# Packed tile numbers, later weight halves and twelve row buffers in a convolution and expert kernel

### What does this kernel compute?

```python
x = x + conv_attention(layernorm_over_channels(x))   # x: (8, 128, 16, 16)
t = tokens(x)                                        # 2048 tokens of 128 channels
# conv_attention: qkv = 1x1 conv; agg = 1x1 grouped conv of a 5x5 depthwise conv of qkv;
#   per head of 16: relu(q), relu(k), linear attention with a row of ones in v;
#   1x1 projection; batch norm
probs = softmax(h @ W_g)                             # h = layernorm(t), 8 experts
top_w, top_idx = top_k(probs, 2)
y = gelu(h @ w1[e] + b1[e]) @ w2[e] + b2[e]          # for the two chosen experts, 128 -> 512 -> 128
x = from_tokens(t + sum over the two of top_w * y)
```

### What does the change do?

SyncE reads one table once, with row and expert packed in one number, and unpacks it by division and remainder; before, it read two tables six tiles at a time inside the loop. Rows get twelve buffers in place of six, loaded up to nine tiles ahead, and `meta` becomes a view of the row buffer. The raw w1 and w2 get buffers of their own; w2 is loaded later, into the space of `ar_kv`. VectorE's lower halves of both weights, and ScalarE's upper halves of w2, stand after the tables. The batch norm's bias is added to `xch` by ScalarE, `scales(0)` stands before the search for the indices, and two groups of GpSimd's and VectorE's instructions stand in another order.

```diff
+UX = 12
+EARLY = 9
-        xs = [ar_t(ROW) for _ in range(U)]
-        meta = [ar_t(2) for _ in range(U)]
+        rows = rr[0].rearrange("p t c -> p (t c)")
+        xs = [rows[:, u * ROW:(u + 1) * ROW] for u in range(UX)]
+        meta = [a[:, C:ROW] for a in xs]
...
@@ SyncE
-            load_tables(0)
-            sp.wait_ge(s_wl, 2 * E)
+            for t in range(0, TILES, LOADED):
+                held.extend(nc.values_load_multi_w_load_instructions(
+                    rtab[0:1, t:min(t + LOADED, TILES)], engines=[mybir.EngineType.SP], ...
+            def load_rows(t):
+                sp.dma_start(xs[t % UX], rows_d[bass.ds(held[t] // E, P), :]).then_inc(s_xl[t % UX], 16)
+            def load_w1(t):
+                sp.dma_start(w1t[t % U], w1p[:, bass.ds(held[t] % E * (2 * F), 2 * F)]).then_inc(s_w1t[t % U], 16)
+            sp.wait_ge(s_wl, E)
             sp.wait_ge(s_q1, CH)
...
-                sp.wait_ge(s_fT, t - U + 1)
-                sp.wait_ge(s_meta, t - U + 1)
-                sp.dma_start(xs[u], rows_d[bass.ds(row, P), :]).then_inc(s_xl[u], 16)
                 sp.wait_ge(s_L1, t - U + 1)
-                sp.dma_start(w1t[u], w1p[:, bass.ds(expert * (2 * F), 2 * F)]).then_inc(s_w1t[u], 16)
-            for t in range(U, TILES):
-                if t % U == 0:
-                    load_tables(t)
-                load(t, t % U)
+                load_w1(t)
+                r = t + EARLY - U
+                if r < TILES:
+                    if r >= UX:
+                        sp.wait_ge(s_ysc[(r - UX) % U], 16 * ((r - UX) // U + 1))
+                    load_rows(r)
@@ GpSimd
-            toeplitz(4)
             for k in range(E // 2):
                 w1_less_row(k)
+            toeplitz(4)
             toeplitz(5)
...
-                nc.gpsimd.tensor_copy(meta[u].bitcast(U32), xs[u][:, C:ROW].bitcast(U32)).then_inc(s_meta, 1)
@@ ScalarE
-            for k in range(E):
-                w2_hi(k)
             kv1_out(0)
             for k in range(E // 2):
                 w1_hi(k)
+            root(slice(NT, SC), s_bnr, 1, s_bnd)
             kv1_out(1)
-            root(slice(NT, SC), s_bnr, 1, s_bnd)
+            nc.scalar.activation(xch, xch, ACT.Identity, bias=bns[:, 1:2]).then_inc(s_xcb, 1)
...
                 copy(gt[:, c * CN:(c + 1) * CN], ps[6 + c % 2][0:E, :]).then_inc(s_gc, 1)
+            for k in range(E):
+                w2_hi(k)
@@ VectorE
-            for k in range(E // 2):
-                w2_lo(k)
             back1(5)
-            for k in range(E // 2, E):
-                w2_lo(k)
...
-            for k in range(E // 2):
-                w1_lo(k)
...
-            link(v.tensor_scalar(xch, xch, bns[:, 1:2], None, ALU.add))
             back1(10)
-            for k in range(E // 2, E):
-                w1_lo(k)
+            for n in range(4):
+                mask(1, n)
             back1(11)
...
-            v.tensor_scalar(rtab[:], tabs[:, 1], float(DUMMY + (SPARE - 1) * P), None, ALU.min).then_inc(s_tab, 1)
+            link(v.tensor_scalar(tabs[:, 1], tabs[:, 1], float(DUMMY + (SPARE - 1) * P), float(E), ALU.min, ALU.mult))
+            v.tensor_tensor(rtab[:], tabs[:, 1], tabs[:, 0], ALU.add).then_inc(s_tab, 1)
+            for k in range(E):
+                w1_lo(k)
...
             v.tensor_scalar(b2s[0:E, :], b2s[0:E, :], S * S, None, ALU.mult).then_inc(s_b2s, 1)
+            for k in range(E):
+                w2_lo(k)
```

More of the change, by code:

```diff
@@ L151, in build @@
         w2v = w2p[:].rearrange("p (k s h) -> p k s h", s=2, h=C)
-        wraw = sb("wraw", E * F)
+        w1raw = sb("w1raw", E * F)
         b2s = sb("b2s", C)
@@ L163, in build @@
         ar_kv.again()
-        gt = ar_kv(NTOK)[0:E]
+        w2raw = ar_kv(E * F)
         rt = sb("rt", 512 + K * NT * E)
@@ L199, in build @@
         q1 = ar_x(NTOK)
+        gt = q1[0:E]
         tabf = ar_x(2 * TAB * (E + 1))
@@ L253, in build @@
         s_band = [sem(f"band_loaded{i}") for i in range(2)]
-        s_w1raw, s_w2raw = [sem(f"w1_loaded{i}") for i in range(2)], sem("w2_loaded")
+        s_w1raw, s_w2raw = sem("w1_loaded"), sem("w2_loaded")
         s_row, s_w1s = sem("row0_spread"), sem("w1_less_row0")
@@ L259, in build @@
         s_pads = sem("pads_zero")
-        s_bnr, s_bnd = sem("bn_var"), sem("bn_std")
+        s_bnr, s_bnd, s_bns, s_xcb = sem("bn_var"), sem("bn_std"), sem("bn_scale"), sem("xch_plus_bias")
         s_ve, s_sd, s_rs = sem("ln_var"), sem("ln_std"), sem("ln_rstd")
@@ L276, in build @@
         s_sc, s_tab = sem("rows_scattered"), sem("tables_ready")
-        s_xl = [sem(f"tile_loaded{u}") for u in range(U)]
+        s_xl = [sem(f"tile_loaded{u}") for u in range(UX)]
         s_w1t = [sem(f"tile_weights_loaded{u}") for u in range(U)]
-        s_fT, s_fxh, s_fxl, s_L1, s_ge1, s_fhh, s_fhl, s_L2, s_y, s_meta = (sem("ffn_" + n) for n in (
-            "x_transposed", "x_hi", "x_lo", "up_done", "gelu_done", "h_hi", "h_lo", "down_done", "y_ready", "meta_kept"))
+        s_fT, s_fxh, s_fxl, s_L1, s_ge1, s_fhh, s_fhl, s_L2, s_y = (sem("ffn_" + n) for n in (
+            "x_transposed", "x_hi", "x_lo", "up_done", "gelu_done", "h_hi", "h_lo", "down_done", "y_ready"))
         s_ysc = [sem(f"y_scattered{u}") for u in range(U)]
@@ L284, in build @@
         s_yt, s_res, s_out = sem("y_transposed"), sem("result_ready"), sem("out_stored")
-        s_taken = sem("y_taken")
         s_chain = sem("vector_chain")
@@ L342, in _ @@
             sp.dma_start(bandf[0][:], band_d[:, 2 * BW:3 * BW]).then_inc(s_band[0], 16)
-            sp.dma_start(wraw[:], w2_d).then_inc(s_w2raw, 16)
+            sp.dma_start(w1raw[:], w1_d).then_inc(s_w1raw, 16)
             sp.wait_ge(s_fw, 2 * CH)
@@ L354, in _ @@
                 sp.dma_start(row0[0:1, :].rearrange("p (t c) -> p t c", c=C), zeros).then_inc(s_row, 16)
-                sp.wait_ge(s_wl, (i + 1) * E // 2)
-                a = slice(i * E // 2 * F, (i + 1) * E // 2 * F)
-                sp.dma_start(wraw[:, a], w1_d[:, a]).then_inc(s_w1raw[i], 16)
+            sp.wait_ge(s_vk, 8)
+            sp.dma_start(w2raw, w2_d).then_inc(s_w2raw, 16)
             sp.wait_ge(s_tz, 12)
@@ L366, in _ @@
             held = []
[L368 to L373, removed]
-            load_tables(0)
-            sp.wait_ge(s_wl, 2 * E)
+            for t in range(0, TILES, LOADED):
+                held.extend(nc.values_load_multi_w_load_instructions(
+                    rtab[0:1, t:min(t + LOADED, TILES)], engines=[mybir.EngineType.SP], min_val=0, max_val=(DUMMY + (SPARE - 1) * P) * E + E - 1,
+                    skip_runtime_bounds_check_because="the table holds rows of tiles and experts only")[1])
@@ L378, in _ @@
+            def load_rows(t):
[3 more added lines that the diff above has]
+            sp.wait_ge(s_wl, E)
             sp.wait_ge(s_q1, CH)
-            for u in range(XB):
-                sp.dma_start(w1t[u], w1p[:, bass.ds(held[u][0] * (2 * F), 2 * F)]).then_inc(s_w1t[u], 16)
+            for t in range(XB):
+                load_w1(t)
@@ L381, in _ @@
             sp.wait_ge(s_fill, 16 * (E + 1))
             sp.wait_ge(s_sc, 16 * K * NT)
[L383 to L389, removed]
-                sp.wait_ge(s_fT, t - U + 1)
-                sp.wait_ge(s_meta, t - U + 1)
-                sp.dma_start(xs[u], rows_d[bass.ds(row, P), :]).then_inc(s_xl[u], 16)
-                sp.wait_ge(s_L1, t - U + 1)
-                sp.dma_start(w1t[u], w1p[:, bass.ds(expert * (2 * F), 2 * F)]).then_inc(s_w1t[u], 16)
@@ L397, in _ @@
-            for t in range(U, TILES):
-                if t % U == 0:
-                    load_tables(t)
-                load(t, t % U)
+            sp.wait_ge(s_gm, 1)
+            for t in range(U):
+                load_rows(t)
+            for t in range(XB, U):
+                load_w1(t)
+            for t in range(U, EARLY):
+                load_rows(t)
+            for t in range(U, TILES):
+                sp.wait_ge(s_L1, t - U + 1)
+                load_w1(t)
+                r = t + EARLY - U
[3 more added lines that the diff above has]
+                    load_rows(r)
@@ L428, in w1_less_row @@
                 pool.wait_ge(s_row, 32 * (2 * k // E + 1))
-                pool.wait_ge(s_w1raw[2 * k // E], 16)
+                pool.wait_ge(s_w1raw, 16)
                 a = slice(k * F, (k + 1) * F)
-                nc.gpsimd.tensor_tensor(wraw[:, a], wraw[:, a], row0[:, k % 4 * F:(k % 4 + 1) * F], ALU.subtract).then_inc(s_w1s, 1)
+                nc.gpsimd.tensor_tensor(w1raw[:, a], w1raw[:, a], row0[:, k % 4 * F:(k % 4 + 1) * F], ALU.subtract).then_inc(s_w1s, 1)
             pool.wait_ge(s_xn[0], 2)
@@ L451, in _, with step @@
                                             rr[r][:, t, :], None).then_inc(s_sc, 16)
-            def keep_meta(t, u, loads):
-                pool.wait_ge(s_xl[u], 16 * loads)
-                pool.sem_inc(s_taken, 1)
-                nc.gpsimd.tensor_copy(meta[u].bitcast(U32), xs[u][:, C:ROW].bitcast(U32)).then_inc(s_meta, 1)
```

(59 more changed lines are left out.)

### Where does the old version spend its time?

How to read it: one execution, slowest core, us unless ns; L and a number is a source line. 1 busy time by engine, 2 the same in 40 slices (tenths; PEclk the granted TensorE clock), 3 DMA queues, 4 the chain that set the end, 5 groups by cost and what they waited for, 6 DMA issues and landing times.

```text
span 267.1 us, 5828 instructions
## 1 busy us (share of the span) xinstructions
PE 198.3 (74%) x1869; PEld 173.4 (65%) x1869; DVE 188.7 (71%) x536; ACT 109.0 (41%) x241; POOL 153.6 (57%) x181
## 2 busy tenths in 40 slices
PE   0597999999969999398665050198897879889763
PEld 0344979998869999286443020097887879778562
DVE  3889979769998597987987920057786768875043
ACT  1473063603012033234897630066665657565000
POOL 3089930396989790000577777306787759776340
PEclk9999899999997999769987566559999999999757
DMA  6900058400134400000011136247686585751193
GB/s 178 363 0 1 2 199 373 158 0 4 26 132 159 158 4 0 10 2 0 31 50 52 59 99 199 63 146 227 192 277 194 188 283 180 243 180 44 60 324 116
DMA packets 22156, 33.24 MB, mean 124 GB/s; under 512 B 3400, under 2 KB 14192, under 8 KB 21344
## 3 DMA queue, kind: packets, MB, share of 16 engines
q1 hardware_dynamic: 17600, 26.10, 29.4%
q0 software_dynamic: 2272, 4.69, 5.4%
q10 hardware_dynamic: 2256, 2.10, 2.4%
HBM read 16.91 MB, written 6.73 MB: 89 GB/s over the span
## 4 chain that ended last, share of the span: by engine, by line
PE 33%; DVE 22%; SPq 16%; issue 9%; DMA 9%; POOL 6%; ACT 3%; ACTq 0%; POOLq 0%; DVEq 0%
PE ps L1058 15%; SPq L395 7%; SPq L393 5%; POOL expert_rows L450 5%; PE ps L1011 4%; DMA ar_t<-expert_rows 4%; DVE w2p L744 4%; SPq L370 4%; PE ps L1085 2%; PE ps L1299 2%; DVE ar_ln L739 2%; PE ps L1111 2%; DMA ar_ln<-in_x_tok 2%; DMA ar_qf<-rank_rows 2%; DVE ar_u L715 2%
## 5 line engine op out<-in xcount | busy, mean ns | idle before, releaser
L319 POOL TENSOR_TENSOR ar_t<-bandf,pwt 128x640 f32<-128x640 f32 (+1 forms) x48 | 53.2, 1149 | 30.2 <-PE ps L1058 18.2
L1058 PE MATMUL ps<-ar_x,ar_t 128*128 128x128 f32 (+2 forms) x480 | 58.6, 283 | 2.7 <-DVE ar_x L721 1.9
L1058 PEld LDWEIGHTS ps<-ar_x,ar_t 128*128 128x128 f32 x480 | 57.7, 200 | 4.4 <-issue 4.4
L450 POOL DMA_INDIRECT expert_rows<-ar_t,rt x32 | 31.2, 974 | 38.6 <-ACT ar_t L595 30.0
L463 POOL DMA_INDIRECT rank_rows<-ar_t x39 | 38.3, 981 | 23.2 <-ACT ar_t L488 12.1
L1011 PE MATMUL ps<-ar_ln 128*128 128x128 f16 x468 | 34.5, 226 | 0.0
L1011 PEld LDWEIGHTS ps<-ar_ln 128*128 128x128 f16 x468 | 31.2, 102 | 0.5
L1231 PE MATMUL ps<-cst,ar_t 128*128 128x128 f32 x39 | 12.3, 317 | 23.7 <-DMA ar_t<-expert_rows 23.6
L972 DVE SCALAR_TENSOR_TENSOR ar_t<-ar_t 128x512 f16<-128x512 f32 x39 | 27.0, 692 | 1.3
L964 DVE SCALAR_TENSOR_TENSOR ar_ln<-ps,ar_ln 128x128 f16<-128x128 f32 x39 | 11.1, 286 | 23.0 <-ACT ar_ln L488 21.3
L488 ACT ACTIVATE ar_kv<-ps 128x512 f32<-128x512 f32 (+1 forms) x20 | 11.2, 596 | 39.6 <-PE ps L1073 22.0
(11 more groups left out here) (136 smaller groups left out, 343.1 us busy)
## 6 DMA issues: line engine op xcount, KB each, us to landing
ar_ln<-w1p SPq DMA_DIRECT2D x39, 256.0 KB, 2.7
ar_t<-expert_rows SPq DMA_DIRECT2D x39, 65.0 KB, 2.4
wraw<-in_w SPq DMA_DIRECT2D x1, 2048.0 KB, 8.4
ar_qf<-in_w1r SPq DMA_DIRECT2D x2, 1024.0 KB, 5.3
wraw<-in_w SPq DMA_DIRECT2D x2, 1024.0 KB, 5.4
bandf<-in_band SPq DMA_DIRECT2D x3, 640.0 KB, 7.0
ar_ln<-in_x_tok SPq DMA_DIRECT2D x4, 256.0 KB, 4.4
ar_u<-in_x_ch ACTq DMA_DIRECT2D x1, 1024.0 KB, 4.7
```

What stands on the lines that cost most here:

```text
L319: ins = engine.tensor_tensor(out[:, o, g0:g1], band, w.unsqueeze(2).unsqueeze(3).broadcast_to(shape), ALU.mult)
L450: pool.indirect_dma_start(rows_d, bass.IndirectOffsetOnAxis(ap=posu[:, r * NT + t:r * NT + t + 1], axis=0), rr[r][:, t, :], None).then_inc ...
L1058: ins = mm_(out[:, :, y0:y1], th[h % 2][:, at:at + P], xpv[ty][:, :, g, y0 + dy:y1 + dy], start=dy == 2, stop=dy == 1)
```

### How fast was the old version?

| what | value |
|---|---|
| median of three runs (lowest, highest) | 267.83 us (265.95, 269.49) |
| the profiled execution: its own time, its span | 268.96 us, 267.1 us |
| busy: TensorE, VectorE, ScalarE, GpSimd | 198.3, 188.7, 109.0, 153.6 us |
| share of the chain of waits: issues on SyncE's queue | 16% |
| of it L395 (w1 of a tile), L393 (rows), L370 (tables into registers) | 6.7%, 5.4%, 3.7% |
| VectorE's lower halves of w2 (L744) in that chain | 3.7% |
| GpSimd's scatters of rows (L450) in that chain | 5.0% |
| GpSimd's copies to `meta` (L457) | 39 of 354 ns mean, 13.8 us |
| GpSimd's scatters of results (L463) | 39 of 981 ns mean, 38.3 us |

### What was expected?

The prediction took SyncE's queue to pace the tile loop, with TensorE the limit once table loads and copies go. Loop 6.5 plus convolution 5 less 1.5 given back is 10 us, from 267.8 to 257.8 us, range 251 to 265.

### Did it help?

Run time went down by 6.0%.

The changed kernel takes 252.58 us as the median of four runs (250.27 to 255.05), against 268.08 us before (265.95 to 269.49): a ratio of 0.940, with an interval of 0.930 to 0.950. Its profiled execution took 255.05 us (span 253.3 us), the one before 268.96 us (span 267.1 us). That execution of the changed kernel is a slow one, 1.9% above its fastest, and the ratio leaves it out. The spans of the two traces differ by 13.8 us, the medians by 15.5 us.

What follows compares the result with a forecast made beforehand.

Steps and rivals of the forecast that it cites:

- SyncE's queue sets the pace of the loop: Tile loop: SyncE's two DMAs a tile (1.27 us) and two table loads every six tiles set the 1.81 us a tile.
- Division and remainder add little: Tile loop: unpacking row and expert adds a little to SyncE's 1.27 us a tile, which stays under TensorE's 1.63 us.
- The prediction's way to a slower kernel: Halves slowed beside scatters start the first tile 5 us later; unpacking adds 0.6 us a tile: 268 us; slower by over 2%: 0.06.
- The 285 us: Whole kernel, slower case: the time if the unpacking's 0.6 us on each of SyncE's tiles is doubled.
- TensorE becomes the limit at 1.63 us a tile, so the loop gains 6.5 us: Tile loop: without table loads and copies TensorE limits at some 1.63 us a tile; 39 tiles at 0.17 give 6.5 us.
- GpSimd pays for the copies beside its scatters: Tile loop: GpSimd makes copies beside its scatters; with them and the table loads gone, TensorE limits at 1.63 us a tile.
- The convolution gives 5 us: Convolution: lower halves delay work TensorE waits for, 1.85 and 2.45 us; with shorter waits elsewhere an estimated 5 us less.
- Sixteen halves at 0.6 us are hidden behind the routing: Behind the routing: VectorE and ScalarE have free time before GpSimd's scatters end near 169.4 us, hiding sixteen halves of 0.6 us.
- the 1.2 us each that the prediction feared: Behind the routing, slower case: halves take 1.2 us each beside GpSimd's scatters, so the first tile starts some 5 us later.
- 1.5 us is given back by SyncE's five table loads ahead of the loop: Before the loop: five table loads of about 1.7 us end near 169.4 us, then three w1 loads; about 1.5 us lost.

### Why the prediction held, and where its terms were off

Forecast was 257.8 us, 10 us less, with a range of 251 to 265 us. The kernel came to 252.6 us, 15.5 us less by the medians (13.8 us between the two traces). Direction and range held; the gain was put at two thirds of its size, and one term had the wrong engine. Two fits are partly luck: about 0.7 of the 5 us in the convolution was an estimate without a row, and the 1.5 us given back came from another engine than the one named.

The main cause of the gain is the tile loop: from the first up-projection to the last result it went from 73.5 to 62.5 us. SyncE read its two tables of tile numbers inside it, six tiles at a time, in 2.2 to 3.5 us each time (2.7 as the mean of five of the six readings, 0.46 us a tile). With the 1.27 us a tile for its two issues and a few waits that kept the loop at 1.8 us a tile, while TensorE can do one in 1.46 us. The table change alone, made in the kernel before, took 7.1 us off the loop (73.5 to 66.4) and the kernel from 267.6 to 260.8 us; put back into the changed kernel it cost 7.9 us of loop and gave 262.1 us. In the chain of waits of the kernel before (start, length, queue and line), the second table of one such reading stands right in front of the next tile's issue:

```profile
200.04 1.41 SPq L370
201.69 0.34 SPq L393
```

Step by step:

- "SyncE's queue sets the pace of the loop." Right. It is the larger part of the loop's gain, 7 to 8 of 11 us by the two runs just named.
- "Division and remainder add little." Right: without table loads SyncE issues the transfers of two tiles 1.30 us apart (its w1 issues at 174.73 and 176.03 us), against 1.27 us before with plain numbers. The prediction's way to a slower kernel, with 0.6 us more a tile for the unpacking, did not come. The 285 us that it gave for twice that is not what its terms add up to: 268 us and 0.6 us more for each of 39 tiles are 291 us.
- "TensorE becomes the limit at 1.63 us a tile, so the loop gains 6.5 us." The mechanism was right, the size was not: 11.0 us. This is the step that made the forecast too high. The prediction's own numbers, 39 us for 21.5 tiles, give 1.816 us a tile and so 0.19 x 39, 7.2 us, and not 0.17 x 39. The 1.63 us came from TensorE's busy time of 1.56 us a tile, in a window where it kept stopping. That number is no pace: twelve pipelined matmuls are booked with 0.83 us, while the next group starts some 0.67 us after their start, so each stop adds to the busy time. The start of one tile's matmuls to the next one's, in a stretch where nothing is late, is 1.46 us, and such stretches stood in the trace of before too (218.90, 220.35 and 221.86 us, three transposes in a row):

```profile
218.90 0.28 PE L1231 MATMUL ps<-cst,ar_t 128*128 128x128 f32 x1
...
219.01 0.83 PE L1011 MATMUL ps<-ar_ln 128*128 128x128 f16 x12
...
219.69 0.61 PE L1263 MATMUL ps<-w2p,ar_t 128*128 x8
...
220.35 0.28 PE L1231 MATMUL ps<-cst,ar_t 128*128 128x128 f32 x1
...
221.86 0.28 PE L1231 MATMUL ps<-cst,ar_t 128*128 128x128 f32 x1
```

  39 tiles at 0.35 us less would be 13.7 us. Behind the first ones some tiles of the changed kernel still come up to 0.6 us late: from the first up-projection's start to the last one's it took 58.6 us, 1.54 us a tile, against 69.6 us before, 1.83 a tile, which is the 11.0 us.
- "GpSimd pays for the copies beside its scatters." Half right. Removing them was worth about 4 us of loop (66.5 us with them, 62.5 without), but hardly by their time: with all copies in place, twelve small buffers in place of six, and TensorE's reads of its table moved ahead of its wait for the weight halves, the loop took 62.3 us, and behind its first three tiles 54.1 us, against 57.0 with six small buffers and 53.5 without copies. A copy could not start before the landing of a scatter issued three tiles before on the same in-order engine. Late landings took 4.4 to 4.6 us in the chain, and three tiles are now 4.4 us. At 1.81 us a tile they were 5.4 us, longer than those landings. The twelve row buffers by themselves are not seen to matter: with the copies in place and the tables read once, the loop took 66.4 us with six row buffers and 66.5 us with twelve.
- "The convolution gives 5 us." Right: 5.1 us. The prediction named two places, 1.85 and 2.45 us, and made up the rest by an estimate. With nothing but the halves gone from VectorE's stream there (those of w1 moved behind the tables, those of w2 left out, and the loads that had waited for them free to go), the kernel before needed 6.3 us less for that stretch and went from 266.65 to 261.9 us. The halves were dearer than their work: those of w2 took 1.75 us as the median and 0.68 us at the least, and GpSimd's eight Toeplitz products beside them took 12.57 us, against 9.88 us with the halves gone. The Trainium skill's page "SBUF — State Buffer", section "Who interferes with whom", says that a VectorE instruction with two SBUF inputs contends with a GpSimd instruction that reads SBUF. By that rule, the traces agree: a half reads two SBUF operands, and so do GpSimd's Toeplitz products. Behind the routing, beside GpSimd's indirect scatters only, the eight w1 halves took 5.01 us together, 0.63 us each.
- "Sixteen halves at 0.6 us are hidden behind the routing." Right for the size, 5.01 and 4.96 us for eight each, and not the 1.2 us each that the prediction feared beside GpSimd's scatters. They ended at 166.2 us, before the rows landed at 167.69, but they were not wholly hidden, as the next step shows.
- "1.5 us is given back by SyncE's five table loads ahead of the loop." Wrong step, though near in size. The five loads took 3.56 us, not 8.5, and were over before the last scatter. What was given back is 2.6 us, and it is TensorE's: its own reads of the expert table stand behind its wait for the weight halves. Those now end at 166.2 us, the reads follow them, and the first transpose starts at 170.26 us, 2.57 us after the rows have landed. With the reads moved ahead of that wait the stretch from the last scatter to the first up-projection fell from 8.30 to 5.98 us, and with the w1 halves moved back into the convolution to 6.0 us.

So the sum of the terms, -6.5 - 5 + 1.5, should have read -11.0 - 5.1 - 0.4 + 2.6, with 0.2 us at the start.

### What carries over to other kernels?

To find the pace that an engine will have once its rival is gone, take the distance between the starts of the same instruction in a stretch where nothing is late, not its busy time over a window in which it kept stopping.
When a copy or a buffer's reuse waits for a DMA to land, and that DMA was issued only a few steps back on the same in-order engine, a faster loop turns that wait into the next limit; more of the small buffers cures it nearly as well as removing the copy.
When work is moved behind a stage, look at what every later engine does after its wait for that work: register loads behind such a wait become visible, and can stand ahead of it.

### What did the runs show of the hardware?

- One of eight equal VectorE operations (128x512, float32 to float16, two SBUF inputs) took 9.4 us when it fell into eight back-to-back GpSimd products, with 0.64 us at the least. Why its sources (`q0` and constants) made it wait through the whole row of products, where the real halves took 1.75 us each, stays open. The same section of the Trainium skill's page "SBUF — State Buffer" calls the contention for the ports that VectorE and GpSimd share an exclusive lock; these traces do not show who held it when.
- SyncE's reads of table numbers into registers took different times in different places: twelve numbers ahead of the loop in 1.96 us (160.92 to 162.88 in the kernel before), twelve in the loop in 2.2 to 3.5 us (3.44 us from 198.25 to 201.69), and 39 ahead of the loop, read by eights, in 3.56 us.
- GpSimd's scatters of results last 1.15 us as the median in the changed kernel and 0.96 us before, where a copy stands between them; with the copies back and twelve small buffers it is 0.97 us. The distance between two of them is then 1.4 us as well. No run told why.
